# A graph attention layer on one core: SyncE fetches a second tile of the last super row by row

### What does this kernel compute?

```python
def reference(x, src, dst, edge_attr_64, W_node, W_edge, a):   # 12500 nodes x 128, 212500 edges x 64
    h = relu(layernorm(x)); hn = (h @ W_node.T).reshape(12500, 4, 32)
    e = (edge_attr_64 @ W_edge.T).reshape(212500, 4, 32)
    att = sum(concat([hn[src], hn[dst], e], -1) * a, -1)
    att = where(att > 0, att, 0.2 * att)
    m = maximum(segment_max(att, dst), 0)
    ex = exp(att - m[dst])
    deg, total = segment_sum(1, dst), segment_sum(ex, dst)
    denom = total + (212500 - deg)[:, None] * exp(-m)
    return x + segment_sum((ex / denom[dst])[:, :, None] * hn[src], dst)
```

### What was edited?

SyncE's turn before the last (`to_come == 1`) now fetches 128 rows, in four parts of 32, for the first tile of the third group of the last super (`EXTRA_SLOT`). Their offsets are one more row of `hand`, which the turn before loads. GpSimd leaves that tile out, and `rows_landed` waits for 128 rows more of SyncE's and for one gather less.

```diff
--- before.py
+++ after.py
@@ -71,7 +71,8 @@
 HAND_FIRST = 3
 HAND_QS = (1, 2, 3)
 HANDED = [b for b in range(HAND_FIRST, SUPERS) if b % RING in HAND_QS]
-HAND_SLOT = GPS - 1
+HAND_SLOT, EXTRA_SLOT = GPS - 1, GPS - 2
+EXTRA_PARTS = (32, 32, 32, 32)
 SP_PARTS, ACT_PARTS = (32, 28, 28), (8, 8, 8, 16)
 EDGES_AT = 1
 SP_ROWS, ACT_ROWS = sum(SP_PARTS), sum(ACT_PARTS)
@@ -119,7 +120,7 @@
 def build(nc, x, x_rows, src_l, hand, dst_l, dst_groups, dst_first, dst_last, edges, w_node, w_edge, a, out):
     table = nc.dram_tensor("h_table", (WINDOWS * P, ROW), F32, kind="Internal").ap()
     table_bytes = table.rearrange("(o r) d -> o (r d)", o=1).bitcast(U8)
-    hand_at = nc.dram_tensor("hand_at", (SUPERS - HAND_FIRST, P), I32, kind="Internal").ap()
+    hand_at = nc.dram_tensor("hand_at", (SUPERS - HAND_FIRST + 1, P), I32, kind="Internal").ap()
     terms = nc.dram_tensor("dst_terms", (GROUPS, TERMS, GROUP), BF16, kind="Internal").ap()
     place_terms = nc.dram_tensor("place_terms", (TERMS + 2, P), BF16, kind="Internal").ap()
     resets = nc.dram_tensor("resets", (GROUPS, HEADS, 2, GROUP), BF16, kind="Internal").ap()
@@ -180,7 +181,7 @@
 
         act_rec = sb("act_rec", [1, PAIRS, 4], I32)
 
-        hand_rows = sb("hand_rows", [SUPERS - HAND_FIRST, P], I32)
+        hand_rows = sb("hand_rows", [SUPERS - HAND_FIRST + 1, P], I32)
         hand_offs = sb("hand_offs", [1, RING, P], I32)
         pe_rec = sb("pe_rec", [1, PAIRS + 1, 4], I32)
         pe_ahead = pe_rec[:, 1:PAIRS + 1, :]
@@ -334,12 +335,12 @@
 
             e.sem_inc(passed, 1)
 
-        def rows_by_hand(e, landed, q, first, count):
-
-            offs = load(nc, e, hand_offs[0:1, q, first:first + count],
+        def rows_by_hand(e, landed, q, first, count, slot=HAND_SLOT, at=None):
+
+            offs = load(nc, e, hand_offs[0:1, q if at is None else at, first:first + count],
                         [WINDOWS * P * ROW_BYTES - ROW_BYTES] * count)
             for k, off in enumerate(offs):
-                e.dma_start(gath[first + k:first + k + 1, q * GPS + HAND_SLOT, 0:ROW].bitcast(U8),
+                e.dma_start(gath[first + k:first + k + 1, q * GPS + slot, 0:ROW].bitcast(U8),
                             table_bytes[:, bass.ds(off, ROW_BYTES)]).then_inc(landed[q], 16)
 
         def hands_before(i, q):
@@ -519,13 +520,19 @@
                 if to_come >= 2:
                     e.wait_ge(d_hand_offs, (b + 2 - HAND_FIRST) * 16 + 16)
                     settle(e)
-                if to_come >= 3:
+                if to_come >= 2:
                     next_offsets(b + 3, (q + 3) % RING)
+                if to_come == 1:
+                    e.wait_ge(d_hand_offs, (SUPERS - HAND_FIRST) * 16 + 16)
                 for k, rows in enumerate(SP_PARTS):
                     if k == EDGES_AT and to_come:
                         next_edges(b)
                     if by_hand:
                         rows_by_hand(e, d_hand_sp, next_q, sum(SP_PARTS[:k]), rows)
+                if to_come == 1:
+                    for k, rows in enumerate(EXTRA_PARTS):
+                        rows_by_hand(e, d_hand_sp, RING - 1, sum(EXTRA_PARTS[:k]), rows,
+                                     EXTRA_SLOT, SUPERS % RING)
 
             e.wait_ge(d_hand_at, 16)
             next_offsets(HAND_FIRST, HAND_FIRST)
@@ -584,7 +591,8 @@
                         settle(e)
                     last = last_turn and q == RING - 1 and g == GPS - 1
                     by_hand = g == HAND_SLOT and handed(i, q)
-                    for t in range(1 if by_hand else 0, LAST_TILES if last else TILES):
+                    extra = g == EXTRA_SLOT and last_turn and q == RING - 1
+                    for t in range(1 if by_hand or extra else 0, LAST_TILES if last else TILES):
                         if t == TILES // 2 and not (isinstance(i, int) and i == 0):
                             wait(e, s_a, ahead - LEAD + 2)
                             settle(e)
@@ -848,10 +856,11 @@
                 if q == 1:
                     at_first -= (EARLY - GPS) * TILES
                 if last_turn and q == RING - 1:
-                    at_first -= GPS * TILES - LAST_LANDED
+                    at_first -= GPS * TILES - LAST_LANDED + 1
                 if handed(i, q):
                     for sems, rows in ((d_hand_sp, SP_ROWS), (d_hand_act, ACT_ROWS)):
-                        e.wait_ge(sems[q], (hands_before(i, q) + 1) * (rows * 16))
+                        more = P if last_turn and q == RING - 1 and sems is d_hand_sp else 0
+                        e.wait_ge(sems[q], (hands_before(i, q) + 1) * (rows * 16) + more * 16)
                         settle(e)
                 e.wait_ge(d_gath[q], i * (each * 16) + at_first * 16)
                 settle(e)
@@ -1527,8 +1536,9 @@
     src_pad[:N_EDGES] = src
     src_l = np.ascontiguousarray(
         src_pad.reshape(SUPERS, GPS * TILES, P).transpose(2, 0, 1))
-    hand = np.ascontiguousarray(
-        src_pad.reshape(SUPERS, GPS, TILES, P)[HAND_FIRST:, HAND_SLOT, 0])
+    tiles = src_pad.reshape(SUPERS, GPS, TILES, P)
+    hand = np.ascontiguousarray(np.concatenate(
+        [tiles[HAND_FIRST:, HAND_SLOT, 0], tiles[SUPERS - 1:, EXTRA_SLOT, 0]]))
     dst_pad = np.full(total, WINDOWS * P - 1, np.int32)
     dst_pad[:N_EDGES] = dst
     follows = np.full((GROUPS, GROUP), -1, np.int32)
```

### Where does the old version spend its time?

How to read it: one execution, slowest core, us unless ns; L and a number is a source line. 1 busy time by engine, 2 the same in 40 slices (tenths; PEclk the granted TensorE clock), 3 DMA queues, 4 the chain that set the end, 5 groups by cost and what they waited for, 6 DMA issues and landing times.

```text
span 2081.8 us, 46638 instructions
## 1 busy us (share of the span) xinstructions
PE 1433.6 (69%) x8371; PEld 1197.8 (58%) x8372; DVE 1572.6 (76%) x4481; ACT 767.2 (37%) x2308; POOL 1539.2 (74%) x1635
## 2 busy tenths in 40 slices
PE   7466867676776675676676677675676676677775
PEld 6455656565665564565565565564564565555564
DVE  8788888888886786786776776786776786786777
ACT  7743334334343333333243233233333243243333
POOL 7777777777777777777777777777777777777770
PEclk9756667666666666565565655666556556565566
DMA  9873434343434334334334334334334334334331
GB/s 277 251 230 97 109 101 118 96 114 99 113 97 113 92 96 113 91 96 112 91 96 112 91 96 112 92 96 112 92 96 111 92 96 111 92 96 111 92 95 30
DMA packets 131420, 230.42 MB, mean 111 GB/s; under 512 B 45556, under 2 KB 90248, under 8 KB 124488
## 3 DMA queue, kind: packets, MB, share of 16 engines
q0 software_dynamic: 51968, 109.76, 23.6%
q1 hardware_dynamic: 44219, 87.75, 12.9%
q10 hardware_dynamic: 34932, 30.38, 4.5%
HBM read 182.03 MB, written 45.71 MB: 109 GB/s over the span
## 4 chain that ended last, share of the span: by engine, by line
POOL 62%; issue 22%; DVE 6%; PE 3%; ACT 2%; DMA 2%; POOLq 1%; ACTq 1%; DVEq 1%; SPq 0%
POOL gath L591 62%; PE bank_rn L1427 1%; DVE vals L994 1%; DVE zz L632 1%; PE bank_p L1484 1%; ACT gath L1155 1%; DMA dst_terms<-gath 1%; DVE bank_rn L874 1%; PE bank_w L1484 1%; DVE vals L640 0%; DMA gath<-h_table,idx 0%; PE bank_rn L1435 0%; POOLq L331 0%; DMA out_x<-x_all 0%; ACT gath L1187 0%
## 5 line engine op out<-in xcount | busy, mean ns | idle before, releaser
L591 POOL DMA_INDIRECT gath<-h_table,idx x1576 | 1492.0, 947 | 481.4 <-issue 477.5
L1484 PEld LDWEIGHTS bank_p<-vals,onehot 128*128 128x128 f32 x1664 | 381.7, 331 | 90.1 <-DVE vals L994 50.7
L1484 PE MATMUL bank_p<-vals,onehot 128*128 128x137 f32 x1664 | 412.5, 441 | 2.8 <-DVE vals L994 2.3
L1272 ACT ACTIVATE ab<-ab_log 128x8 f32<-128x8 f32 x209 | 43.5, 208 | 964.7 <-DVE ab_log L921 808.7
L1484 PEld LDWEIGHTS bank_w<-vals,onehot 128*128 128x128 f32 x1664 | 319.1, 282 | 98.7 <-DVE vals L994 70.6
L1484 PE MATMUL bank_w<-vals,onehot 128*128 128x137 f32 x1664 | 346.5, 388 | 29.4 <-DVE vals L994 29.2
L1460 PE MATMUL bank_s<-s_live,onehot_bits 128*128 128x24 bf16 x1672 | 79.3, 181 | 353.1 <-ACT onehot_bits L1300 352.6
L1460 PEld LDWEIGHTS bank_s<-s_live,onehot_bits 128*128 128x128 bf16 x1672 | 74.8, 109 | 379.7 <-ACT onehot_bits L1300 374.9
L886 DVE SCALAR_TENSOR_TENSOR onehot_bits<-bank_w,tables,zz 128x1024 bf16 (+1 forms) x209 | 268.3, 1284 | 24.7 <-issue 6.8
L1427 PEld LDWEIGHTS bank_rn<-w_edge_bd,ef 128*128 128x128 f32 x1664 | 273.7, 261 | 8.3 <-DMA ef<-in_edges 8.3
L1427 PE MATMUL bank_rn<-w_edge_bd,ef 128*128 128x8 f32 x1664 | 269.7, 304 | 7.9 <-DMA ef<-in_edges 7.9
(11 more groups left out here) (188 smaller groups left out, 1643.8 us busy)
## 6 DMA issues: line engine op xcount, KB each, us to landing
ef<-in_edges SPq DMA_DIRECT2D x51, 1024.0 KB
gath<-h_table SPq DMA_DIRECT2D x3256, 0.5 KB
out_x<-x_all ACTq DMA_DIRECT2D x210, 128.0 KB
gath<-h_table,idx POOLq DMA_INDIRECT x1576
gath<-h_table ACTq DMA_DIRECT2D x1480, 0.5 KB
x_all<-in_x SPq DMA_DIRECT2D x14, 448.0 KB, 11.4
out_x<-x_all SPq DMA_DIRECT2D x14, 448.0 KB
h_table<-gath SPq DMA_DIRECT2D x11, 462.0 KB
```

Of the source, the lines that this page charges most:

```text
L591: e.indirect_dma_start(gath[:, q * GPS + g, t * ROW:(t + 1) * ROW], None, table, bass.IndirectOffsetOnAxis(idx[:, q, g * TILES + t:g * TIL ...
L1484: ins = e.matmul(half_p[q], onehot[q][:, t, :], vals[q][:, t, :], start=(t == 0), stop=(t == TILES - 1))
```

### How long did it take before?

| | |
|---|---|
| time, median of 3 runs | 2083.94 us (2083.38 to 2087.62) |
| the profiled execution: its own time, span | 2083.75 us, 2081.8 us |
| POOL (GpSimd) busy | 1539.2 us (74%) |
| DVE (VectorE) busy | 1572.6 us (76%) |
| PE (TensorE) busy | 1433.6 us (69%) |
| ACT (ScalarE) busy | 767.2 us (37%) |
| gathers at L591, POOL | x1576, mean 947 ns |
| L591: idle before | 481.4 us, of it 477.5 us "issue" |
| chain that ended last | POOL 62%, issue 22%, DVE 6%, PE 3% |

### Faster or slower?

New time over old: 1.005, so close to no change.

The changed kernel takes 2094.12 us (median of 8 runs, 2092.35 to 2097.41) against 2083.86 us before (8 runs): a ratio of 1.005, 95% interval 1.0039 to 1.0061, so 10.3 us slower. The profiled execution took 2096.29 us, 2.2 us above that median; its span is 2094.5 us against 2081.8 us.

What follows compares the result with a forecast made beforehand. GpSimd bounds the end before; afterwards SyncE's rows, 1992.2 + 51.4 = 2043.6 plus 2 to 2.7 us landing, delay the last column add by 6.5 to 7 us: 2091.0 us forecast, range 2087.5 to 2093.5.

Steps and rivals of the forecast that it cites:

- GpSimd bound, one gather of 1.25 us saved: Near the kernel's end GpSimd's back-to-back gathers set the pace; one fewer brings the rows 1.25 us earlier, 0.06% of the time.
- The length of the row block, put at 51.4 us: SyncE's turn before the last: four parts of 32 rows, each 2.0 us offset loading plus 10.85 us issue, ending at 2043.6.
- Landing, put at 2 to 2.7 us: After SyncE's last row issue: a DMA lands some 2.7 us later, a plain row perhaps 2 us, before the column add.
- the sum of both, put at 6.5 to 7 us: Last super's column add: row block plus landing start it at 2045.6 to 2046.3, not 2039.14, all of it reaching the end.
- The reset flags, up to 1 us more: Flag load now behind the rows at about 2043.9; should land just before the first scan, could cost up to 1 us.
- the edge load was placed at 1991.85: SyncE's turn before the last: edge load issued at 1991.85 for 0.35 us, with the extra rows standing behind it.

### Why the direction was right and the size too small

**The main cause.** SyncE issues the 128 row fetches one after another, behind the load of the next edges in its turn before the last. From the issue of that edge load to the last super's column add, which needs the rows, it takes 54.29 us, in both profiles of the changed kernel. In the kernel before, only 47.29 us lay between the two, and the add waited for GpSimd's last gather. With the edge load where it was before, at 1991.85, the change therefore costs 54.29 less 47.29, which is 7.00 us; the rest of the 10.3 us measured is an edge load that came later than that. Three runs stand behind the first part. With the first 32 rows moved ahead of the edge load and nothing else changed, the kernel took 2083.64 us, level with the 2084.27 us of the kernel before beside it. With 16 rows fewer it took 2088.59 us, 5.5 us less than with 128. With the longer offset table and its loads kept but no extra rows it took 2084.28 us, as before. Contention does not explain the loss, since the same 128 small DMAs cost nothing measurable in the better place.

**GpSimd bound, one gather of 1.25 us saved: right, and lost as forecast.** GpSimd issues one gather less, but it starts its last one 13.25 us before SyncE starts its last row. Even with 32 rows moved ahead no gain could be measured (ratio 0.9996, 0.9987 to 1.0006); 1.25 us would be 0.9994, which that interval does not exclude.

**The length of the row block, put at 51.4 us: right.** From the end of the edge load's issue (1997.89) to the end of the last row's (2050.50) it took 52.6 us. The offset loads took 2.1 to 2.2 us each, against the 2.0 us read from rows of before.

**Landing, put at 2 to 2.7 us: too long.** The last row took 1.19 us from the start of its issue to landing (1.39 us in the second profile), and the add started 1.33 us after the issue ended. The Trainium skill ("DMA: Bandwidth & Descriptors", section on the anatomy of one DMA) gives about 2.0 us as the fixed cost of a DMA, with the path from GpSimd as its case. The 528-byte row that SyncE issued here took less; the measured 1.19 us is what decides. This miss and the 1.2 us on the block offset each other, by luck, and the sum of both, put at 6.5 to 7 us, came out at 7.00.

**The reset flags, up to 1 us more: did not occur.** They were issued at 2050.72, and the first scan, at 2054.15, had waited only for TensorE.

**The step that failed: the edge load was placed at 1991.85, as one trace had it.** The prediction took that for a fixed time and gave the range no term for it. In the changed kernel's profile the load came at 1997.54, 5.69 us later, and 5.69 plus 7.00 is the 12.69 us by which the add moved. Two things moved it.

First, the super whose walk holds the edge products began 3.91 us later (its column add at 1969.10, not 1965.19). Most of that came from the start of the kernel: GpSimd waited 4.05 us for the first super to be released, at 168.21, and its last gather, which should have started at 2034.14 with one less to do, started at 2037.01.

Second, the stretch from that column add to the edge load took 28.44 us and not 26.66 us. The 32 edge products at its end took 4.14 us, as before; for the most part it was the 16 matmuls just ahead of them, which took 3.54 us at a granted clock of 0.58 in place of 2.15 us at 1.00. With 112 extra rows this second part stands alone: the 16 matmuls took 4.02 us, the edge products 6.84 us at 1.2 GHz in place of 4.15 us, and the load came at 1996.40. In the second profile of the changed kernel the column add was 5.93 us later, the matmuls and edge products took 2.97 and 6.83 us, and the load came at 2001.29. The Trainium skill ("TensorE: Matmul & The Clock Gate", Part 1) says that the point at which the clock turns varies from run to run. The edge products of 4.14 us in one profile of the changed kernel and of 6.83 us in the other agree with that.

For the median, 10.26 us less 7.00 leaves 3.3 us of a later edge load. This is a subtraction, as only profiled runs show the load itself, but it was no matter of a few executions: all eight runs took at least 2092.35 us, where 2083.86 plus 7.00 would be 2090.86. With 112 rows, where only 0.59 us would be lost at an unmoved edge load, the kernel was 4.3 us slower than before, which leaves 3.7 us.

**What the trace of before showed, and what it hid.** That TensorE's pace varies stood in it. Of its 52 blocks of 32 edge products, 22 took 6.8 us or more and 30 took 3.6 to 4.4 us. Three in a row, the last of them in the turn before the last:

```profile
1910.77 6.83 PE L1427 MATMUL bank_rn<-w_edge_bd,ef 128*128 128x8 f32 x32
...
1951.82 6.83 PE L1427 MATMUL bank_rn<-w_edge_bd,ef 128*128 128x8 f32 x32
...
1987.67 4.15 PE L1427 MATMUL bank_rn<-w_edge_bd,ef 128*128 128x8 f32 x32
```

The load at 1991.85 stood behind a short block; a long one there would have cost 2.7 us and could have been priced. What was hidden is that in the kernel before nothing at the end hangs on this: the column adds wait for GpSimd, with VectorE idle for 6.85 us before the last but one and 5.44 us before the last. With 112 rows, where the matmuls and the load were 4.5 us late, the idle time before the last add but one shrank to 3.87 us and that add came at 2003.27, against 2003.10 before. The change makes SyncE's rows the last to arrive, and with them the end inherits whatever delays TensorE's products. The range of 2087.5 to 2093.5 us had no term for it, and the measured 2094.12 us lies 0.6 us above.

**What stays open.** The edge load stood at 1991.85 and 1992.46 in the two profiles without extra rows, and at 1996.40, 1997.54 and 2001.29 in the three with all of them behind it. With 32 rows moved ahead the edge products ended at 1996.3, late as well, there because the super had begun late. The times point to a late load in all eight runs of the changed kernel and, with 112 rows, in nine of ten. Up to the load the programs differ little, and in the kernel with only the table and offset loads added it came early. Whether the extra code or its placement makes the late cases likelier, or the kernel before is late as often and hides it, was not settled. Nor was the origin of GpSimd's wait at 168.21, which was absent with the table alone and with 112 rows. In the second profile of the changed kernel that wait was 1.95 us, but GpSimd's last gather started at 2039.88: its gathers kept it busy for 1495.0 us and not 1490.8 us, some 4 us in sum, and why is not known.

### What carries over to other kernels?

Work put on an idle engine starts where its program order allows, not where the engine is idle: find the wait that stands before it, add the full serial time, and compare the end with that of the work it replaces. If the wait before it hangs on another engine whose pace varies, take its time as a range, from the same work in the other turns of the trace and from several profiles; a slack that hid the variation before may be just what the change uses up. Filling the time ahead of the wait (here 32 of 128 rows, where SyncE had idled for some 9 us) took back the whole loss of 10.3 us, while the gather that was moved off GpSimd was worth 1.25 us at most.

### What did the runs show of the hardware?

- A single-row DMA of 528 bytes, with its source offset in a register, occupied SyncE for 0.24 us and came every 0.335 us. Loading 32 offsets into registers took 2.1 to 2.2 us, which is a sixth of each part of 32 rows; loading 16 took 1.23 us.
- The last such row landed 1.19 us, 1.39 us and 1.19 us after the start of its issue, in three profiles; the column add behind GpSimd's indirect gathers started 3.58 to 3.75 us after the start of the last gather.
- The same 32 matmuls took 4.09 to 4.23 us or 6.83 to 6.84 us in the same place of the program, by the clock that TensorE had just then (granted 0.86 around products of 4.15 us, 0.50 around products of 6.84 us).
